# Two post-norm layers on one core: one quantizer stripe moved from the first FFN to the second, and VectorE's accumulation one tile behind

### Which function is being tuned?

```python
x = L0_attn_x                                    # (4, 512, 512) f32
x = layernorm(x + attn(x, L0_Wqkv, L0_bqkv, L0_Wo, L0_bo))     # one head, d = 128
x = layernorm(x + ffn0(x))                       # hidden 2048
x = layernorm(x + attn(x, L1_Wqkv, L1_bqkv, L1_Wo, L1_bo))
x = layernorm(x + ffn1(x))                       # hidden 1376

def ternary(w, scale):                           # ffn0: silu(x Wg) * (x Wu), then Wd
    thr = mean(abs(w)) * 0.7
    return sign(w) * (abs(w) > thr) * scale

def nf4(w):                                      # ffn1: w1, w2, w3
    flat = w.reshape(-1, 64)
    absmax = max(abs(flat), axis=1)
    idx = searchsorted((CODE[:-1] + CODE[1:]) / 2, flat / absmax)
    return (CODE[idx] * absmax).reshape(w.shape)
```

### What was edited?

Nine stripes lie in the first FFN and three in the second. The tiles with two steps are fewer, and tiles at the start of a batch have none. VectorE accumulates in tile n what ScalarE prepared in tile n - 1; the heights have three buffers in the first FFN. GpSimd's whole numbers stand ahead of `lo0` in its list. `add_y` takes the place of `scale_y` and `add_x`: one buffer of 512 columns, scaled and added bank by bank. Groups of the transposing plan, maxima and scales move to other tiles.

```diff
@@ -75,10 +75,13 @@
-STRIPES0 = 10
-TWO_STEPS = ([n for n in range(5, NT0, 2)] + [NT0 * b + j for b in range(1, B) for j in (3, 8, 10, 12, 14)])[:NQ * STRIPES0 - (N0 - 3)]
-CUM0 = [sum(1 + (i in TWO_STEPS) for i in range(3, n + 1)) for n in range(N0)]
-CUM1 = [NQ * STRIPES0 + min(2 * NQ, max(0, 2 * NQ * (n - 3) // 12)) for n in range(N1)]
+STRIPES0 = 9
+STRIPES1 = 12 - STRIPES0
+ONE_STEP = [n for n in range(3, N0) if n % NT0]
+TWO_STEPS = ([n for n in range(5, NT0, 3)] + [NT0 * b + j for b in range(1, B) for j in (3, 8, 10, 12)])[:NQ * STRIPES0 - len(ONE_STEP)]
+CUM0 = [sum(i <= n for i in ONE_STEP + TWO_STEPS) for n in range(N0)]
+CUM1 = [NQ * STRIPES0 + min(NQ * STRIPES1, max(0, NQ * STRIPES1 * (n - 3) // 14)) for n in range(N1)]
 assert CUM0[-1] == NQ * STRIPES0
@@ -98,12 +101,12 @@
 DONE_AT = [tile_of(NQ * s + NQ - 1) for s in range(12)]
 GROUPS = ((0, 4), (4, 4), (8, NT1 - 8))
-W3_AT = {2: 0, 3: 1, DONE_AT[10][1] + 3: 2, DONE_AT[11][1] + 3: 3}
-ROWS_AT = 10
+W3_AT = {2: 0} | {DONE_AT[NSTR + c][1] + 3: c for c in (1, 2, 3)}
+ROWS_AT = 2
 X_AT = [(0, 3, 1), (0, 9, 2), (0, 20, 3), (0, 27, 4), (0, 43, 5), (0, 59, 6), (1, 3, 9), (1, 7, 10), (1, 13, 11)]
-T_PLAN = sorted([(0, DONE_AT[s][1] + 4 + g, 0, "w", s, g) for s in range(NSTR) for g in range(3)]
+T_PLAN = sorted([(0, DONE_AT[s][1] + 5 + g, 0, "w", s, g) for s in range(NSTR) for g in range(3)]
                 + [(phase, n + kt, 1, "x", i, kt) for phase, n, i in X_AT for kt in range(KT)]
                 + [(1, ROWS_AT, 1, "rows", 0, 0)])
 T_OF_W = {(g[4], g[5]): i for i, g in enumerate(T_PLAN) if g[3] == "w"}
@@ -111,8 +114,8 @@
 T_ROWS = next(i for i, g in enumerate(T_PLAN) if g[3] == "rows")
 T_FIRST1 = next(i for i, g in enumerate(T_PLAN) if g[0] == 1)
-MAX_AT = {2: 1, 4: 2, 6: 3, 8: 7, 10: 4, 12: 5, 14: 6}
-MAX3_AT = {34: 0, 38: 1, 42: 2, 46: 3}
+MAX_AT = {3: 1, 5: 2, 7: 3, 9: 7, 11: 4, 13: 5, 15: 6}
+MAX3_AT = {38: 0, 40: 1, 44: 2, 48: 3}
 RC_COUNT = {s: i + 1 for i, s in enumerate([0] + list(MAX_AT.values()) + [NSTR + c for c in MAX3_AT.values()])}
@@ -190,8 +193,10 @@
         nacc_end = view(big, 23040, 32)
         mdiag = [rc[:, 0:P], view(attn, 2112, P), view(attn, 2240, P)]
-        rise = [[view(big, 23072, STRIPE), reg] for reg in (view(attn, 0, STRIPE), view(w_reg, 0, STRIPE))]
-        one_rise = [[view(big, 23072, 704, BF16), reg] for reg in (view(attn, 0, 704, BF16), view(w_reg, 0, 704, BF16))]
+        rise = [[view(big, 23072, STRIPE), view(attn, 0, STRIPE), view(attn, 5120, STRIPE)],
+                [view(big, 23072, STRIPE), view(w_reg, 0, STRIPE)]]
+        one_rise = [[view(big, 23072, 704, BF16), view(attn, 0, 704, BF16), view(attn, 5120, 704, BF16)],
+                    [view(big, 23072, 704, BF16), view(w_reg, 0, 704, BF16)]]
         t_act = [view(attn, 1408, 352, U8), view(attn, 5632, 352, U8)]
         t_pool = [view(attn, 1760, 352, U8), view(attn, 6144, 352, U8)]
         w3h = view(big, 0, 2816, F16).rearrange("p (k f) -> p k f", k=NT1)
@@ -205,7 +210,7 @@
         pT = view(attn, 4608, 2048).rearrange("p (t q) -> p t q", t=TT)
         hring = view(attn, 2560, 1024, F16).rearrange("p (s f) -> p s f", s=4)
         lring = view(attn, 3584, 1024, F16).rearrange("p (s f) -> p s f", s=4)
-        xs = [view(attn, 4608, 2048)] * (B - 1) + [view(big, 0, 2048)]
+        xs = [view(attn, 4608, 512)] * (B - 1) + [view(big, 0, 512)]
         wraw1 = view(big, 15872, 1536)
         am3 = view(big, 16000, STRIPE)
         ytmp = view(attn, 5632, 512)
@@ -512,24 +517,28 @@
                 wait(pool, nf.rel, m - 1 if q > 2 else m - 3)
                 pool.tensor_scalar(t_pool[tile_of(m)[0]], nraw[s % 2], scale, offset, ALU.mult, ALU.add).then_inc(nf.tp, 1)
-            def quantizer(phase, n):
-                if n + 1 < len((CUM0, CUM1)[phase]):
-                    for m in steps_at(phase, n + 1):
+            def whole_at(phase, n):
+                if n < len((CUM0, CUM1)[phase]):
+                    for m in steps_at(phase, n):
                         if m % NQ in (2, 4, 6):
                             whole(m)
+            def stripes_at(phase, n):
                 for s in range(NSTR + 4):
                     if FIRST_AT[s] == (phase, n + 2):
                         norm(s)
                 for s in range(NSTR + 4):
-                    if DONE_AT[s] == (phase, n - 1):
+                    if DONE_AT[s] == (phase, n - (2, 1)[phase]):
                         dequant(s)
             for n in range(N0):
                 b, j = divmod(n, NT0)
+                if n:
+                    whole_at(0, n + 1)
                 lo0(n)
                 if n:
-                    quantizer(0, n)
+                    stripes_at(0, n)
             pool.wait_ge(s_bo1, 16)
             for b in range(B - 1):
@@ -546,7 +555,8 @@
             for n in range(N1):
                 lo1(n)
-                quantizer(1, n)
+                whole_at(1, n + 1)
+                stripes_at(1, n)
         @block.scalar
@@ -631,10 +641,11 @@
             def height(m):
                 s, q = divmod(m, NQ)
                 phase = tile_of(m)[0]
-                wait(act, nf.stt, m - 1)
+                bufs = len(rise[phase])
+                wait(act, nf.stt, m - bufs + 1)
                 if q == 0:
                     act.wait_ge(nf.xn, s + 1)
-                    act.activation(one_rise[phase][m % 2], nraw[s % 2], ACT.Relu, scale=BIG,
+                    act.activation(one_rise[phase][m % bufs], nraw[s % 2], ACT.Relu, scale=BIG,
                                    bias=-BIG * float(BOUNDS[ONE])).then_inc(nf.rel, 1)
                     return
                 _, _, factor, both, _ = pair(q)
@@ -643,7 +654,7 @@
                 else:
                     act.wait_ge(nf.tp, 3 * s + q // 2)
                 t = (t_pool, t_act)[q % 2][phase]
-                act.activation(rise[phase][m % 2], t, ACT.Relu, scale=factor, bias=both).then_inc(nf.rel, 1)
+                act.activation(rise[phase][m % bufs], t, ACT.Relu, scale=factor, bias=both).then_inc(nf.rel, 1)
             def heights(steps):
                 for m in steps:
@@ -753,7 +764,7 @@
                 heights(steps[1:])
                 if j in (8, 9):
                     normalize(3 + b, B - 1 if b == 0 else b - 1, (0, 1) if j == 8 else (2, 3))
-                if n == 30:
+                if n == 32:
                     act.wait_ge(v_wsc, 1)
                     act.activation(wq_h, wraw1, ACT.Copy, scale=fac[:, 7:8]).then_inc(a_wq, 1)
@@ -1278,15 +1289,16 @@
                 for m in which:
                     s, q = divmod(m, NQ)
                     phase, acc = tile_of(m)[0], nacc[s % 2]
+                    at_m = m % len(rise[phase])
                     dve.wait_ge(nf.rel, m + 1)
                     if q == 0 and s >= STRIPES0:
                         dve.wait_ge(w_mm, 3 * (s - NSTR - 1))
                     elif q == 0 and s >= 2:
                         dve.wait_ge(t_mm, T_OF_W[s - 2, 2] + 1)
                     if q == 0:
-                        TS(acc, one_rise[phase][m % 2], float(STEPS[ONE]), float(NF4[ONE]), ALU.min, ALU.add).then_inc(nf.stt, 1)
+                        TS(acc, one_rise[phase][at_m], float(STEPS[ONE]), float(NF4[ONE]), ALU.min, ALU.add).then_inc(nf.stt, 1)
                     else:
-                        TTo(acc, acc, rise[phase][m % 2], ALU.subtract if pair(q)[4] < 0 else ALU.add).then_inc(nf.stt, 1)
+                        TTo(acc, acc, rise[phase][at_m], ALU.subtract if pair(q)[4] < 0 else ALU.add).then_inc(nf.stt, 1)
                     dve.drain()
             def inverse_maxima(s):
@@ -1359,15 +1371,14 @@
                 TS(fac[:, 7:8], fac[:, 6:7], SCALE, None, ALU.mult).then_inc(v_bq, 1)
                 dve.drain()
-            def scale_y(b):
+            def add_y(b):
                 dve.wait_ge(ff[0].d_mm, NT0 * (b + 1))
                 for t in range(TT):
-                    TTo(xs[b][:, t * H:(t + 1) * H], Y[t][:, :], sc_bc[:, :], ALU.mult).then_inc(ff[0].y_rd, 1)
-            def add_x(b, tiles):
-                for t in tiles:
-                    TTo(x_tile(b, t), x_tile(b, t), xs[b][:, t * H:(t + 1) * H], ALU.add)
-                dve.drain()
+                    TTo(xs[b], Y[t][:, :], sc_bc[:, :], ALU.mult).then_inc(ff[0].y_rd, 1)
+                    dve.drain()
+                    TTo(x_tile(b, t), x_tile(b, t), xs[b], ALU.add)
+                    dve.drain()
             dve.wait_ge(s_bcol, 16)
@@ -1421,23 +1432,21 @@
                 t_lo_groups(0, n, 0)
                 silu_up(0, n)
                 if b >= 1 and j == 1:
-                    scale_y(b - 1)
-                which = steps_at(0, n)
+                    add_y(b - 1)
+                which = steps_at(0, n - 1)
                 steps(which[:1])
                 t_lo_groups(0, n, 1)
                 steps(which[1:])
-                if b >= 1 and j in (2, 3):
-                    add_x(b - 1, (2 * j - 4, 2 * j - 3))
-                if b >= 1 and j == 4:
```

(21 more changed lines are left out.)

### What did one profiled run look like?

The page is one execution under the profiler, slowest core; times in us unless marked ns, Lnnn a source line. Parts: engine busy times, 40 slices in busy tenths (PEclk is TensorE's granted clock), DMA queues, the critical chain, the costliest instruction groups (busy, mean ns, idle before and its releaser), DMA issues.

```text
span 946.7 us, 11481 instructions
## 1 busy us (share of the span) xinstructions
PE 898.2 (95%) x4260; PEld 443.1 (47%) x4260; DVE 552.1 (58%) x877; ACT 491.6 (52%) x638; POOL 355.1 (38%) x219
## 2 busy tenths in 40 slices
PE   8999998999799896999999999998999999999996
PEld 4556444444344442444445554554444444444442
DVE  1477877899657886788744775665622311131145
ACT  4678777766577665865852444676620123022110
POOL 0565456456455465565655100254520111012000
PEclk9999999999899997999999999999999999999998
DMA  9941600010001010100000000000000001000101
GB/s 349 415 196 61 267 1 32 31 34 32 0 31 62 32 62 0 62 32 1 32 32 1 1 1 1 1 1 1 0 1 1 1 1 45 1 1 0 45 34 56
DMA packets 9991, 46.23 MB, mean 49 GB/s; under 512 B 1488, under 2 KB 2256, under 8 KB 7120
## 3 DMA queue, kind: packets, MB, share of 16 engines
q1 hardware_dynamic: 9360, 44.46, 12.2%
q10 hardware_dynamic: 576, 1.05, 0.3%
HBM read 41.31 MB, written 4.19 MB: 48 GB/s over the span
## 4 chain that ended last, share of the span: by engine, by line
PE 69%; DVE 11%; ACT 7%; issue 5%; POOL 5%; DVEq 3%; DMA 1%; ACTq 0%; POOLq 0%
PE bank L968 16%; PE bank L959 16%; PE bank L1086 12%; PE bank L1033 6%; PE bank L845 5%; DVE big L1289 4%; PE bank L857 3%; PE bank L878 3%; PE bank L920 3%; PE bank L897 2%; POOL attn L486 2%; PE bank L924 2%; ACT big L646 2%; ACT attn L629 2%; POOL attn L513 1%
## 5 line engine op out<-in xcount | busy, mean ns | idle before, releaser
L959 PE MATMUL bank<-x_reg,big 128*128 128x512 f16 x1040 | 243.9, 381 | 0.0
L968 PE MATMUL bank<-x_reg,big 128*128 128x512 f16 x1040 | 243.9, 381 | 0.0
L486 POOL TENSOR_TENSOR attn<-sring,attn 128x512 f16<-128x512 f32 x64 | 110.0, 1719 | 178.4 <-ACT attn L667 178.3
L1274 DVE SCALAR_TENSOR_TENSOR sring<-bank,u_sc,sring 128x512 f32<-128x512 f32 x108 | 80.2, 742 | 154.7 <-PE bank L968 147.9
L959 PEld LDWEIGHTS bank<-x_reg,big 128*128 128x128 fp8e4 (+1 forms) x1040 | 102.1, 98 | 123.9 <-issue 5.9
L968 PEld LDWEIGHTS bank<-x_reg,big 128*128 128x128 fp8e4 (+1 forms) x1040 | 102.2, 98 | 117.6 <-issue 1.9
L659 ACT ACTIVATE sring<-bank,g_sc 128x512 f32<-128x512 f32 x108 | 73.4, 680 | 127.1 <-PE bank L959 124.0
L1033 PE MATMUL bank<-big,attn 128*128 128x512 fp8e4 x512 | 125.7, 391 | 0.1
L545 POOL TENSOR_TENSOR attn<-sring,attn 128x512 f16<-128x512 f32 x24 | 30.1, 1255 | 159.8 <-ACT attn L683 159.8
L1289 DVE TENSOR_TENSOR big<-big 128x1408 f32<-128x1408 f32 x36 | 68.3, 1898 | 28.6 <-ACT big L646 28.3
L1033 PEld LDWEIGHTS bank<-big,attn 128*128 128x128 f16 x512 | 51.3, 101 | 58.8 <-issue 6.0
(11 more groups left out here) (144 smaller groups left out, 1071.7 us busy)
## 6 DMA issues: line engine op xcount, KB each, us to landing
big<-w_in SPq DMA_DIRECT2D x24, 704.0 KB, 4.2
big<-gate_T_in SPq DMA_DIRECT2D x4, 1024.0 KB, 12.3
big<-up_T_in SPq DMA_DIRECT2D x4, 1024.0 KB, 21.8
x_nat<-x_nat_in SPq DMA_DIRECT2D x4, 1024.0 KB, 22.4
big<-down_T_in SPq DMA_DIRECT2D x4, 1024.0 KB, 19.5
x_reg<-x_T_in SPq DMA_DIRECT2D x3, 1024.0 KB, 19.8
out<-x_nat SPq DMA_DIRECT2D x3, 1024.0 KB, 3.9
x_reg<-x_T_in ACTq DMA_DIRECT2D x4, 256.0 KB, 5.8
```

Of the source, the lines that this page charges most:

```text
L486: pool.tensor_tensor(lring[:, n % 4, :], sring[:, n % 2, :], hring[:, n % 4, :], ALU.subtract).then_inc(ff[0].lo, 1)
L959: m = pe.matmul(gate_ps(n)[:, :], w, x, start=(i == 0), stop=(i == len(ops[0]) - 1))
L968: m = pe.matmul(up_ps(n)[:, :], w, x, start=(i == 0), stop=(i == len(ops[1]) - 1))
L1274: STT(out=sring[:, n % 2, :], in0=up_ps(n)[:, :], scalar=sc, in1=sring[:, n % 2, :], op0=ALU.mult, op1=ALU.mult).then_inc(f.h, 1)
```

### How long did it take before?

| what | before |
|---|---|
| time, median of 3 runs | 948.17 us |
| the profiled execution | 948.82 us |
| its span | 946.7 us |
| TensorE matmul busy (PE) | 898.2 us, 95% |
| VectorE busy (DVE) | 552.1 us, 58% |
| ScalarE busy (ACT) | 491.6 us, 52% |
| GpSimd busy (POOL) | 355.1 us, 38% |
| chain that ended last, by engine | PE 69%, DVE 11%, ACT 7%, issue 5%, POOL 5% |
| mean granted TensorE clock | 0.983 |

### What did the forecast say?

TensorE was taken to set the pace in the first FFN, with gaps waiting for VectorE. A gain of 24 us, less 9 us at batch ends and 4 us in the second FFN, gave 11 us net: 937 us, range 928 to 946 us.

### Did it help?

New time over old: 0.997, so close to no change.

The changed kernel takes 944.35 us, the median of 20 runs (942.62 to 946.25), against 948.11 us of the kernel before in 20 runs (943.65 to 949.71). The medians lie 3.8 us apart; the ratio over all runs is 0.997, with an interval of 0.9958 to 0.9981, so the changed kernel is faster, by 0.2 to 0.4%. In 5 of its 20 runs the kernel before took 943.7 to 944.8 us and in the other 15 it took 947.6 to 949.7 us, so so small a gain shows only over many runs. Forecast were 937 us, in a range of 928 to 946 us: the direction held, and of the 11 us of gain about a third came.

The account below looks back on a forecast made before the run.

Parts of the forecast that it names:

- 24 us gained in the first FFN: First FFN: 14.3 us from two large waits, about 4 us from the clock and 6 us of other gaps.
- 9 us lost at its batch ends: First FFN: clearing the output banks outlasts TensorE's other work, a new stall of some 3 us at three batch ends.
- 4 us lost in the second FFN: Second FFN: 24 steps replace 16, ScalarE is close to full over the first tiles, 4 us of stalls.
- the two large waits: First FFN: TensorE's waits of 8.4 us behind a reduction and 5.9 us for a diagonal both go, 14.3 us.
- 13 us of small gaps: First FFN: TensorE's other gaps besides the two large waits, of which 6 us were counted as gained.
- The clock was to give back: First FFN: of some 8 us lost to TensorE's slower clock, about 4 us return as the large waits go.
- VectorE's waits for heights: First FFN: with steps trailing heights by a tile, VectorE's 16.9 us of idle time before the steps should mostly go.
- moved work would no longer meet its old obstacles: First FFN: the reduction and the diagonal no longer meet the same transposes, so both large waits go, 14.3 us.
- The clearing itself: Batch ends, first FFN: fourth bank free after four scalings of 0.68 us and three additions of 1.35 us, 6.8 us.
- The 3.5 us of other work: Batch ends, first FFN: TensorE has about 3.5 us of gate and up work to cover the bank clearing.
- the 16.4 us forecast: Second FFN: eight more steps cost ScalarE about 16.4 us, on top of 36.6 of 48 us already busy.
- The rival that was named: Batch-end stalls halve the clock, ScalarE falls behind in second FFN, other collisions replace the large waits: 952 us; slower 0.09.

### Why the size was missed

The forecast was 937 us, 11 us less than before: 24 us gained in the first FFN, 9 us lost at its batch ends and 4 us lost in the second FFN. Measured were 944.35 us against 948.11, a gain of 3.8 us.

**The main cause.** VectorE's list had, ahead of what TensorE waits for, work that TensorE did not need yet, and this took most of the gain. In the first FFN TensorE got a new wait of 18.9 us in three pieces, in place of the 9 us forecast: the down projection of a new batch waits until VectorE has cleared the four output banks, and ahead of the third clearing VectorE itself stood 10.57 us at the maxima of the last w3 stripe, whose load came late. In the second attention, for which the sum had no term, 5.1 us were lost. With three edits of order that leave the stripes and the distance of a tile alone, the kernel took 926.75 us: the maxima of the last w3 stripe at tile 50 in place of 48, the four banks scaled together at the batch ends, and the additions of the last batch behind the maxima of the scores. So these three places cost the changed kernel 17.6 us.

**Which steps failed.** Two terms of the sum: the 9 us at the batch ends, which measured 18.9 us, and nothing at all for the second attention, which measured 5.1 us. A third was mis-sized the other way: without the bank waits the first FFN would have gained 11.9 + 18.9 = 30.8 us (an estimate from the profiles), not 24. The second FFN lost 2.6 us in place of 4, and 0.4 us went ahead of the compared stretch: 30.8 - 18.9 - 5.1 - 2.6 - 0.4 = 3.8 us. That the time still lay between 928 and 946 us is partly luck, as the larger gain covered much of the larger losses.

**The gain in the first FFN: mechanism right, size too low.** It was said that the two large waits would go, and they went: 8.4 us behind a reduction and 5.9 us for a diagonal, with nearly all the smaller waits. Of the 30.2 us that TensorE waited there before, 2.9 us are left beside the 18.9 us of the new kind. That is more than forecast: of 13 us of small gaps only 6 us were counted. The clock was to give back about 4 us, and TensorE's busy time for the same matmuls fell by 3.4 us. VectorE's waits for heights, 16.9 us in one group of steps, fell to 0.2 us. Both parts of the change are needed for it. With the steps put back into the tile of their heights the kernel took 953.1 us, slower than before the change; with ten stripes in the first FFN again, and the distance kept, 945.31 us, where nine took 936.4 us without the wait for the DMA. In the run with ten the double tiles lay elsewhere too, so the 8.9 us are not those of the eight steps alone. No run put back the moved groups of the transposing plan, the moved scales or GpSimd's new order, so their share is not shown.

**The batch ends: mechanism right, size wrong.** Forecast was that scaling and adding bank by bank would stall the next down projection by 3 us at each of three batch ends, 9 us in all. Measured were 5.49, 2.39 and 11.06 us. With the banks scaled together they were 2.62, 0 and 7.91 us, so the order of the clearing makes 8.4 us of them, close to the 9. The rest is another cause. With the maxima of the last w3 stripe two tiles later the three were 5.50, 2.39 and 2.19 us: the load of that stripe stands behind another in SyncE's list, which waits for the 56th height; fewer double tiles moved that height from tile 44 to 49, and VectorE stood 10.57 us at the maxima in tile 48. It was forecast only that moved work would no longer meet its old obstacles; that it could meet a new one, a load tied to the count of steps, was put at nothing. This alone cost 8.0 us of the run (944.35 against 936.4).

The clearing itself was taken as 6.8 us, with 1.35 us for an addition from the trace before. It took 5.3, 6.2 and 5.6 us at the three ends, as an addition lasted 0.80 us on average. In the trace before, the same operation lasted between 0.68 and 3.03 us, so its mean was no duration to carry over. The 3.5 us of other work that were counted as cover fit: 6.2 and 5.6 us less 3.5 give 2.7 and 2.1 us, and at these two ends, freed of the late load, TensorE waited 2.39 and 2.19 us.

The first batch end waits longer than the second, and 2.62 us of it stayed when the banks were scaled together. VectorE comes to this clearing late: at the second end it waited 1.0 us for TensorE before it could begin, and here, at 200.64 us, not at all. These lines of the changed kernel stand ahead of it:

```profile
194.84 2.55 POOL L510 TENSOR_TENSOR big<-big,am 128x1408 f32<-128x1408 f32 x1
194.99 2.43 DVE L1124 TENSOR_SCALAR rp<-rp 128x11 int32<-128x11 int32 x1
...
197.47 1.37 POOL L518 TENSOR_SCALAR attn<-big 128x1408 uint8<-128x1408 f32 x1
197.49 1.37 DVE L1128 TENSOR_SCALAR rinvp<-rp 128x11 int32<-128x11 int32 x1
```

Two operations of VectorE on 11 elements last 2.43 and 1.37 us, and each ends with the operation of GpSimd that began just ahead of it. The kernel before has the second of them where GpSimd has nothing to do, and there it takes 0.17 us:

```profile
201.62 0.17 DVE L1117 TENSOR_SCALAR rinvp<-rp 128x11 int32<-128x11 int32 x1
```

The Trainium skill, SBUF — State Buffer, section "SBUF: two separate sides", calls the pair of ports that both engines share an exclusive lock: whichever of a GpSimd operation and a VectorE operation in a two-port mode starts first holds it for its whole instruction, and the other is blocked. The ends of the four lines agree with that; the trace does not show in which mode VectorE's operations ran. With 0.17 us for each, the two operations last some 3.5 us longer than undisturbed, an estimate from these rows; that this makes the 2.62 us of wait was tested by no run.

**The second attention: no term at all.** The sum had nothing for it, and it lost 5.1 us. The last batch's additions now run ahead of the maxima of the scores, so softmax starts later and the projection that reuses its bank waits 5.3 us; before it waited 0.6 us. Of the 5.1 us, 3.3 us are idle time of TensorE and 1.8 us are busy time: from 498 to 502 us, at the end of the wait and behind it, the granted clock was 0.50, and the 24 matmuls of that projection took 7.38 us, where they took 5.34 us before. With that batch put back into the old order the kernel took 940.81 us, 3.5 us less, and the stage was 80.5 us long again in place of 85.5.

**The second FFN: size near, mechanism another.** Forecast were 4 us of loss as ScalarE becomes nearly full over the first tiles. Measured were 2.6 us. ScalarE's busy time over the whole stage did rise by 14.9 us (118.6 to 133.5), near the 16.4 us forecast, but in the same 48 us counted from the start of the stage only from 36.6 to 37.3 us, and no wait of TensorE names it. The waits there are two others: 3.4 us for the diagonal of the row scales, which moved to tile 2, and 3.5 us for GpSimd's scaling of a stripe ahead of its transposes. Before, 3.2 us were waited in this stage. The size is itself uncertain: in the runs that leave this stage as it is, it took 377.8 to 381.8 us, against 375.2 us in the one profile before, so that the loss was 2.6 to 6.6 us.

**The rival that was named**, a slower kernel at 952 us by halved clocks at the batch ends and a saturated ScalarE, did not come about, though one part of it did: these two slices show the clock beside the third batch end of the changed kernel.

```profile
380.00:400.00 20.00, 13.08 (x65) 6.17 (x62) 7.42 (x10) 5.49 (x9) 5.07 (x4) 0.95 0.21 73
400.00:420.00 20.00, 15.85 (x64) 6.79 (x65) 13.52 (x23) 10.60 (x11) 11.23 (x7) 0.79 0.00 0
```

TensorE was idle for 11.06 us, and the mean granted clock of the next slice is 0.79. Before, a like dip to 0.74 stood at the wait of 8.4 us that is gone, so one dip was exchanged for another; over the whole first FFN TensorE's busy time still fell by 3.4 us for the same matmuls.

### What carries over to other kernels?

Here an accumulation that follows its producer by a tile, together with fewer steps, made the waits inside the pipeline vanish; but every other thing tied to "step number m" moved in time with it. Before moving such a schedule, list what hangs on each count, the transfers above all, and compare the tile in which the transfer can start with the tile that consumes it. An engine that works through one list in order turns one late input into a delay of everything behind it, so what a consumer on the critical path needs first (free banks, maxima) belongs ahead of what nobody waits for (additions to a residual).

### What was not expected of the hardware?

The same short wait was followed by a lower clock in one run and not in another. In the changed kernel and in the run with the last maximum later, TensorE is idle for 3.42 and 3.43 us at the same place, the row scales at the start of the second FFN. The slice behind it, 15 us without any gap, first in the changed kernel and then in the other:

```profile
595.08:610.08 15.00, 15.00 (x75) 7.35 (x74) 5.50 (x9) 8.18 (x12) 7.19 (x5) 1.00 0.01 2
```

```profile
584.00:599.00 15.00, 15.00 (x65) 7.06 (x65) 4.70 (x8) 6.83 (x10) 4.81 (x3) 0.84 0.01 2
```

The same time held 75 matmuls at a clock of 1.00 and 65 at a mean of 0.84. These are the first 12 matmuls of the next tile, in the same order:

```profile
594.91 2.75 PE L970 MATMUL bank<-x_reg,big 128*128 128x512 f16 x12
```

```profile
584.31 5.02 PE L970 MATMUL bank<-x_reg,big 128*128 128x512 f16 x12
```

A granted clock of 0.50 is 1.2 GHz; a mean of 0.84 is then a stay there of about a third of the slice, (1 - 0.84) / 0.5, and the rows of the second kernel show it, with 0.50 from 583 to 588 us and 1.00 from 589 us on. The Trainium skill, TensorE: Matmul & The Clock Gate, section "What's actually happening", names two states of the clock, 1.2 and 2.4 GHz, and says that they are set by how busy the array has been; the 0.50 and 1.00 of these rows agree with the two states. From the first gate matmul of the second FFN to the end the changed kernel took 377.8 us and the other 381.8 us, though their waits in the stage are nearly the same (6.9 and 6.6 us): a part of what an edit in an early stage gains can be lost or won again later by the clock alone. It needs no edit at all: of the 20 runs of the changed kernel the three with a mean clock of 0.986 took 942.62 to 942.68 us, and the six with 0.981 took 945.20 to 946.25 us. The run with the last maximum later gained 11.5 us in the first FFN (its second attention starts at 468.07 us and not at 479.55), 7.1 us over the profiled spans and 8.0 us in the median.
